# A transformer layer on eight cores: the copy of the attention accumulators out of PSUM moves from VectorE to ScalarE

### What does this kernel compute?

```python
x = L0_attn_x                                   # (8, 2048, 2048) f32
x = x + attn(_layernorm(x), Wqkv, b_qkv, Wout, b_out)
x = x + ffn(_layernorm(x), gate_w, gate_scale, up_w, up_scale, down_w, down_scale)

def attn(x, Wqkv, b_qkv, Wout, b_out):          # 32 heads of 64
    qkv = (x @ Wqkv + b_qkv).reshape(B, S, 3, H, hd)
    q = _rope(qkv[:, :, 0], cos, sin)           # on the first 32 of 64
    k = _rope(qkv[:, :, 1], cos, sin)
    v = qkv[:, :, 2]
    scores = einsum('bthd,bshd->bhts', q, k / sqrt(hd))
    scores = where(cols > rows, -10000.0, scores)
    attn = softmax(scores, axis=-1)
    return einsum('bhts,bshd->bthd', attn, v).reshape(B, S, D) @ Wout + b_out

def ffn(h, ...):                                # weights are uint8-valued, 2048 to 8192 and back
    g = h @ ((gate_w - 128) * gate_scale).T
    u = h @ ((up_w - 128) * up_scale).T
    return (silu(g) * u) @ ((down_w - 128) * down_scale).T
```

### Which lines change?

The copies of `oA` and `oB` are ScalarE activations (Identity) in place of VectorE copies, and the semaphore that they raise is ScalarE's. ScalarE first waits until the slot of `oc` has been read by the products of the pair two before (`oc_rel`). The one PSUM tensor of 2048 columns for the scores is two tensors of 1024 each. `pq_rel` holds a list with one entry, where it held the entry; `sp_cp` is not used.

```diff
-            rwait("tensor", pq_rel[par])
+            for _r in (pq_rel[par] or []):
+                rwait("tensor", _r)
...
-                pq_rel[par] = (ev, rope_done)
-
-                def tp(par=par, tt=tt, scr=scr, fcbase=fcbase, rope_done=rope_done):
+                sp_cp = None
+                pq_rel[par] = [(ev, rope_done)]
+
+                def tp(par=par, tt=tt, scr=scr, fcbase=fcbase,
+                       rope_done=rope_done):
...
-                pq_rel[par] = (ev, cv)
+                pq_rel[par] = [(ev, cv)]
...
-        sABbig = sb.enter_context(nc.psum_tensor("sABbig", [P, 2048], F32))
-        sAB = [sABbig[:, 0:1024], sABbig[:, 1024:2048]]
+        sAB = [sb.enter_context(nc.psum_tensor(f"sAB{i}", [P, 1024], F32)) for i in range(2)]
...
+        oc_rel = [None, None]
...
-                wait("vector", mm, av_last)
-                emit("vector", lambda e, s=ocs: e.tensor_copy(
-                    oc[0:65, s, 0, :], oA[0:65, :]), None)
-                oc_done = emit("vector", lambda e, s=ocs: e.tensor_copy(
-                    oc[0:65, s, 1, :], oB[0:65, :]), ev)
-                o_rel[0] = (ev, oc_done)
+                wait("scalar", mm, av_last)
+                rwait("scalar", oc_rel[ocs])
+                emit("scalar", lambda e, s=ocs: e.activation(
+                    oc[0:65, s, 0, :], oA[0:65, :], AF.Identity), None)
+                oc_done = emit("scalar", lambda e, s=ocs: e.activation(
+                    oc[0:65, s, 1, :], oB[0:65, :], AF.Identity), es)
+                o_rel[0] = (es, oc_done)
 
                 def attnorm(fc=fc, ocs=ocs, oc_done=oc_done, aslot=qg % 2,
                             slot_free=units_done[qg - 2]):
                     rsl = fc % 2
-                    wait("vector", ev, oc_done)
+                    wait("vector", es, oc_done)
...
                     mub = emit("vector", lambda e, s=h2sl, c=ocs: e.tensor_mul(
                         stg2[0:64, s, :], oc[0:64, c, 1, :], repsb[0:64, 1, :]), ev)
+                    oc_rel[ocs] = (ev, mub)
```

### What did one profiled run look like?

One profiled execution on the slowest core, in us unless ns is written; L12 is line 12 of the kernel. 1 busy time (PEld: TensorE's weight loads), 2 busy tenths in 40 slices (PEclk: granted clock), 3 DMA queues, 4 the chain that ended last, 5 costly groups with the idle time before them and its releaser, 6 DMA issues.

```text
span 5582.1 us, 60030 instructions; the slowest of 8 cores (5513.7 to 5582.1 us)
## 1 busy us (share of the span) xinstructions
PE 4619.8 (83%) x21072; PEld 2007.2 (36%) x21072; DVE 1892.6 (34%) x2765; ACT 1045.8 (19%) x1267; POOL 1998.0 (36%) x3784
## 2 busy tenths in 40 slices
PE   4678889853766778854999989999899998899997
PEld 2233333321222223322444434444334443344443
DVE  4655551155544444422333212332113331133301
ACT  1200000032446567631111100111001110011100
POOL 1011101001112221122666445665446654466643
PEclk8789999955788899987999999999999999999999
DMA  4233324313334554444666566665666656566655
GB/s 96 73 64 56 57 46 59 52 41 63 87 91 100 111 107 93 106 98 117 153 154 154 144 157 161 153 153 142 164 159 151 152 135 166 151 152 153 153 140 139
DMA packets 768744, 656.38 MB, mean 118 GB/s; under 512 B 266416, under 2 KB 731456, under 8 KB 764224
## 3 DMA queue, kind: packets, MB, share of 16 engines
q0 software_dynamic: 522592, 503.77, 39.5%
q1 hardware_dynamic: 245856, 148.78, 10.3%
HBM read 446.53 MB, written 58.98 MB: 91 GB/s over the span
## 4 chain that ended last, share of the span: by engine, by line
PE 46%; DMA 4%; DVE 1%; issue 1%; POOL 1%; SPq 0%; ACT 0%; DVEq 0%; ACTq 0%; POOLq 0%
PE pu L821 16%; PE pg L821 16%; PE pu L915 7%; PE pg L915 6%; DMA x1b<-x_scr 4%; PE psh L870 1%; DVE outst L943 1%; POOL wgub L97 1%; PE psh L773 0%; SPq L97 0%; DMA wgub<-wd_t 0%; DVE outst L939 0%; PE ptp L758 0%; DMA x1buf<-x_scr 0%; DVE stats L201 0%
## 5 line engine op out<-in xcount | busy, mean ns | idle before, releaser
L821 PE MATMUL pg<-xn2f,wgub 128*128 128x512 bf16 x4096 | 905.1, 382 | 35.0 <-DVE gl L829 20.6
L821 PE MATMUL pu<-xn2f,wgub 128*128 128x512 bf16 x4096 | 894.5, 379 | 0.2
L315 PE MATMUL pq<-wbuf,xnf 128*128 128x512 bf16 x3072 | 752.5, 402 | 80.0 <-DVE xnf L301 43.4
L97 POOL DMA_DIRECT2D wgub<-wd_t x1024 | 540.9, 600 | 559.6 <-PE pu L915 439.5
L97 POOL DMA_DIRECT2D wgub<-wg_t x1024 | 540.8, 602 | 429.6 <-PE pg L821 372.1
L97 POOL DMA_DIRECT2D wgub<-wu_t x1024 | 541.0, 604 | 349.1 <-PE pu L821 300.5
L821 PEld LDWEIGHTS pg<-xn2f,wgub 128*128 128x128 bf16 x4096 | 402.0, 98 | 528.3 <-issue 54.3
L821 PEld LDWEIGHTS pu<-xn2f,wgub 128*128 128x128 bf16 x4096 | 400.6, 98 | 484.1 <-issue 2.4
L915 PE MATMUL pg<-wgub,h_sb 128*128 128x512 bf16 x2048 | 465.0, 385 | 38.4 <-DVE outst L943 36.2
L535 ACT ACTIVATE ebAB<-sABbig,consts 128x1024 bf16<-128x1024 f32 x384 | 429.3, 1206 | 261.3 <-PE sABbig L515 261.3
L915 PE MATMUL pu<-wgub,h_sb 128*128 128x512 bf16 x2048 | 453.9, 379 | 21.2 <-DVE outst L943 21.2
(11 more groups left out here) (91 smaller groups left out, 3492.7 us busy)
## 6 DMA issues: line engine op xcount, KB each, us to landing
wgub<-wg_t POOLq DMA_DIRECT2D x1024, 128.0 KB, 2.5
wgub<-wu_t POOLq DMA_DIRECT2D x1024, 128.0 KB, 2.5
wgub<-wd_t POOLq DMA_DIRECT2D x1024, 128.0 KB, 2.5
wobuf<-wout POOLq DMA_DIRECT2D x256, 128.0 KB, 8.6
wbuf<-wqkv POOLq DMA_DIRECT2D x192, 128.0 KB, 9.0
xbuf<-x SPq DMA_DIRECT2D x16, 1024.0 KB, 5.3
xresb<-x POOLq DMA_DIRECT2D x64, 256.0 KB, 3.7
x_scr<-o1st POOLq DMA_DIRECT2D x64, 256.0 KB, 2.9
```

The source lines that it names most:

```text
L97: return emit(e, lambda eng, o=out_ap, i=in_ap: eng.dma_start(o, i), ctr)
L315: emit("tensor", lambda e, d=dcc, t=tt, w=wslot, p=par: e.matmul(pq[p][:, :], xnf[:, d, t * P:(t + 1) * P], wbuf[:, w, d, :], start=(d == ...
L821: mmv = emit("tensor", lambda e, d=dcc, i=icl, s=slot, ps=ps: e.matmul(ps[:, :], wgub[:, s, d, i * P:(i + 1) * P], xn2f[:, d, :], start=(d ...
```

### How fast was the old version?

| | |
|---|---|
| time, median of 2 (lowest, highest) | 5570.14 us (5568.79, 5571.48) |
| the profiled execution | 5583.98 us |
| its span, slowest core (core 2) | 5582.1 us |
| spans of the 8 cores | 5513.7 to 5582.1 us |
| busy: TensorE matmul, VectorE, ScalarE, GpSimd | 4619.8, 1892.6, 1045.8, 1998.0 us |
| attention: first value product, last `oc` product | 1122.9 us, 2458.4 us |
| granted TensorE clock, mean of the 8 cores | 0.911 to 0.913 |

### What was predicted before the run?

Only attention changes: VectorE's chain bounds the first group, TensorE's work comes close in the second, and ScalarE's copies cost time in the last two. 25 + 45 + 56 - 35 = 91 us, 5570 to about 5480 us, range 5435 to 5550.

### What happened to the run time?

Run time went down by 0.84%.

The ratio of the changed kernel's time to the time before is 0.9916, with a 95% interval of 0.9892 to 0.9939: 0.84% faster, 5570 x 0.0084 = 47 us (by the interval 34 to 60 us). The forecast was 91 us, 5480 us. The two profiled executions took 5515.83 and 5583.98 us.

The account below looks back on a forecast made before the run.

Parts of the forecast that it names:

- Direction and mechanism: Attention stage: value products wait 249 us for VectorE's copies queued behind the normalisation; moving them saves 91 us.
- First group: First query group: VectorE's chain is the period and only the copies leave it, 1.65 us times 15, 25 us saved.
- Second group: Second query group: a two-slot oc lets TensorE run a pair ahead, returning 45 of the 73 us of waits.
- last two groups: Query groups 3 and 4: all 56 us of copy waits come back, as normalisation mostly ends before the pair does.
- ScalarE's price: Copies put exponentials off 1.1 us a pair: 35 us over 32 pairs of groups 3 and 4, hidden in 1 and 2.
- The rival: Identity copies in attention: two table loads for each of 64 pairs, 164 us, about 5640 us; slower by over 2%: 0.07.

### Why was the prediction half right?

**Direction and mechanism: right.** The copies of the accumulators stood in VectorE's ordered queue behind a normalisation that waits for a DMA round trip, and moving them to ScalarE made the kernel faster: ratio 0.9916, 47 us. This is shown by the groups' times, medians of eight cores. The first query group, where VectorE's chain is the period, fell from 239.2 to 203.8 us and the second from 324.5 to 307.9; the third changed by -3.8 and the fourth by +6.5. With ScalarE's copies in the first two groups alone the attention stage took the same time to 1 us (1252.9 against 1251.9 us). So the main cause of the gain is VectorE's shorter chain, and TensorE's freedom to run ahead of it, in the first two groups: 35.4 + 16.6 = 52 us; the last two give nothing. The forecast of 91 us was about twice the gain.

**First group, forecast 25 us, measured 35.4: the term was too small.** The shorter period was right: 15.6 us fell to 14.0 (medians). The forecast left out the lead. The first four intervals between pairs took 35.9 us in place of 51.0, since TensorE doesn't wait for the chain until the two slots of `oc`, the buffer that the copies fill, are full.

**Second group, forecast 45 us of 73, measured 16.6; last two groups, forecast all 56 us of waits given back: the step that failed.** It took a wait for the copy as time that comes back when the copy leaves VectorE's queue. The copy waits did vanish: 63.5, 36.5 and 13.7 us of them in groups 2, 3 and 4 by medians of eight cores (the 73 us were those of one core, the slowest there). But VectorE's normalisation was as late as before, and TensorE waited for it elsewhere: 21.2 us in group 2 and 19.1 us in group 3 for a K load, and 21.3 us in group 2 in the output projection, for VectorE's add. None of these waits was there before. Together with 9 to 10 us more for ScalarE in each group they took back 52 of the 63.5 us in group 2 and 28 of the 36.5 us in group 3.

The wait for the K load is the stall at each group's boundary: there the last pair's reciprocals queue on GpSimd behind 32 loads of output weights. The change let TensorE go one pair further and then stopped it again. The changed kernel's timeline after group 2:

```profile
1633.38 16.92 POOL L97 DMA_DIRECT2D wobuf<-wout  x32
...
1650.01 0.79 POOL L97 DMA_DIRECT2D rb_scr<-rdbuf  x1
1663.31 0.54 POOL L97 DMA_DIRECT2D repsb<-rb_scr  x1 [12.51 <-DMA rb_scr<-rdbuf]
1666.23 0.68 DVE L616 TENSOR_TENSOR attnout<-oc,repsb 64x512 bf16<-64x512 f32 x1 [27.04 <-DMA repsb<-rb_scr]
...
1667.77 0.46 SPq L97 DMA_DIRECT2D attnout<-stg  x1
1667.79 0.59 ACT L581 ACTIVATE oc<-oA 65x512 f32<-65x512 f32 x1 [18.40 <-DVE stg L621]
...
1668.90 0.44 SPq L97 DMA_DIRECT2D kbuf<-k_scr  x1
...
1672.84 0.58 PE L515 MATMUL sAB<-qbuf,kbuf 64*128 64x512 bf16 x1 [23.03 <-DMA kbuf<-k_scr]
```

Two waits end with the same late product on VectorE: ScalarE's copy needs the slot, 18.40 us, and a later K load sits on SyncE's queue behind the store of that product, so TensorE's next scores wait 23.03 us. Which of the two would bind alone was not tried. By medians of eight cores the first two intervals of a group took 47.4, 52.2 and 53.2 us before (groups 2, 3, 4) and 49.4, 51.3 and 41.1 after: only in group 4, where a pair is 20 us long, did two pairs cover the stall. With the loads spread over four pairs the same intervals were 36.0, 35.1 and 41.2 us with the copies on ScalarE, and 33.0, 34.2 and 38.8 us with the copies on VectorE; that edit alone made the attention stage of the kernel before 44.6 us shorter.

The waits in the output projection have a smaller block of the same kind ahead of them. Twice in each of the groups 2 to 4, 16 more weight loads are issued, and no run moved these. In group 2 of the changed kernel:

```profile
1520.24 1.06 POOL L97 DMA_DIRECT2D wobuf<-wout  x2 [0.95 <-issue]
1521.28 0.51 POOL L97 DMA_DIRECT2D rb_scr<-rdbuf  x1
1534.10 0.53 POOL L97 DMA_DIRECT2D repsb<-rb_scr  x1 [12.31 <-DMA rb_scr<-rdbuf]
...
1538.62 0.69 DVE L675 TENSOR_TENSOR o1st<-pw,xresb 128x512 f32<-128x512 f32 x1
...
1539.45 5.52 PE L665 MATMUL pw<-wobuf,attnout 128*128 128x512 bf16 x16 [12.79 <-DVE o1st L675]
```

The landing of the reciprocals' store is seen 12.31 us after its issue ended, VectorE's add stands behind the products that wait for it, and TensorE stands 12.79 us for the add. That these 16 loads make the landing slow is read from the order in the trace and not shown by a run.

**ScalarE's price, forecast 1.1 us for each pair and 35 us in the last two groups: near in size, and partly by luck.** In group 4 it shows bare: beyond the first two intervals the group went from 315.6 to 334.2 us, 18.6 us over 13 intervals, 1.4 us each. The forecast counted only the exponentials put off. TensorE's wait for ScalarE grew by 9.4 us in the group, 0.6 us for each pair; at one boundary it was 1.23 us before, 1.89 with the copies and 2.87 with every copy issued twice. The other part, 12.3 us, is TensorE's own busy time, at a granted clock of 0.910 in this group where it was 0.930 before. One core of the changed kernel kept 0.934; with the same waits its group 4 took 388.0 us, against 397.6 us for the median core. So about half of the price came with the lower clock, which the forecast put at nothing; why the clock fell is not shown. With every copy issued twice, groups 3 and 4 grew by 16.3 and 16.9 us more, 1.0 to 1.1 us for each pair, and group 1 by 3.6. What was wrong besides is what the price was set against: in group 3 it ate what the other waits had left. In group 2, put down as hidden, the doubled copies cost 9.8 us, so the price is paid there too in part.

**The rival, two table loads at each pair for Identity, 164 us: fell.** The changed kernel has one table load at the exponentials, as before, and none at the copies. The Trainium skill, page "ScalarE: Activation LUTs", section "Table sets: the hidden batching unit", says that identity is in every set; by that rule the time does not go to 5640 us, and the trace agrees, with 0 loads in 64 pairs. Reading it off the Square activation of the layernorm, which did load a table, was a wrong inference.

### What carries over to other kernels?

Before counting a wait for a late engine as time to be won, ask what else waits for that engine. Work that leaves a steady chain gives back its part with every turn. A stall of one block of issues on another queue is only moved, to the next consumer of the late result, until the buffers between are deep enough to cover it: here 52 of 63.5 us in the second group turned up in other waits. Moving work to the engine that feeds the critical matmuls costs about its full length or more wherever that engine sets the pace (here 1.1 to 1.4 us a pair in the longest group, in part with a lower TensorE clock). So place it by stage: ScalarE in the short groups, VectorE in the long one. With the loads spread, that mix would give 204.9 + 304.2 + 329.7 + 378.1 = 1216.9 us of attention, an estimate from the group times; it was not run. Nor was the plain alternative, VectorE's copies issued ahead of the two products for which VectorE sits waiting. And look at the order of a shared DMA queue first: 32 loads issued at once cost this kernel 44.6 us, nearly what the whole change gained.

### What did the runs show of the hardware that was not expected?

- ScalarE's copy of 65x512 f32 from PSUM took 0.58 to 0.59 us and VectorE's 0.69 us. Two in a row start 0.49 us apart (2150.54, 2151.03), so they overlap by 0.10 us. The Trainium skill, page "ScalarE: Activation LUTs", section "What ACT_TABLE_LOAD costs", gives an overlap of about 93 ns for activations in a row; the trace agrees.
- A small round trip slows down much while block loads are in flight: the landing of the reciprocals' store was seen 12.51 us later behind the 32 loads after group 2 and 12.31 us later behind 16 loads, where in the middle of group 1 it was 1.61 us.
- The granted TensorE clock of the first group hardly moved when its waits shrank, 0.53 to 0.56 on the slowest cores: the engine was busy for 104 of 204 us, in place of 109 of 238.
- In the last group about half a microsecond more of waiting for each pair went with a lower granted clock, 0.910 in place of 0.930, and with 321.8 us of busy time in place of 309.5 for the same matmuls. With VectorE's copies back in the last two groups it was 0.930 again.
